# The gate of the first mixture of experts moved into the program of its dense experts

### Which function is being tuned?

```python
def _moe(t, gate_w, gate_b, mlp1_w, mlp1_b, mlp2_w, mlp2_b):
    T = t.shape[0]
    logits = t @ gate_w + gate_b
    top_v, top_i = jax.lax.top_k(logits, K)
    probs = jax.nn.softmax(top_v, axis=-1)
    w = jnp.zeros((T, E), t.dtype).at[jnp.arange(T)[:, None], top_i].set(probs)

    def body(acc, ew):
        w1, b1, w2, b2, we = ew
        h = _swiglu(t @ w1 + b1)
        y = h @ w2 + b2
        return (acc + we[:, None] * y, None)
    acc0 = jnp.zeros((T, t.shape[1]), t.dtype)
    acc, _ = jax.lax.scan(body, acc0, (mlp1_w, mlp1_b, mlp2_w, mlp2_b, w.T))
    return acc
```

### What does the change do?

The function `gate` is gone as a block of its own. Its steps stand in the block of the experts: TensorE makes the logits (into PSUM bank 6), then the first two up tiles, turns the gates (into bank 7), makes two more up tiles, and then the products with the second biases (banks 6 and 7). VectorE does the gates ahead of its first expert step, with fewer waits between independent steps; it copies the turned gates out behind the second up tile and adds the bias products to the residual behind the fourth. The expert's first bias load and the weight loads are issued in this one block, too. The sizes of all products are unchanged.

```diff
-def gate(c, layer, gates, top, given, residual=False):
...
 def experts_0(c, given):
...
-    BH, BY = 0, 4
+    BH, BY, BG = 0, 4, 6
...
         gates = sb("gates", [P, B, E])
-        gate(c, "f0", gates, 2, given, residual=True)
...
+            @block.gpsimd
+            def _(pool):
+                pool.iota(lane_i[:], pattern=[[1, E]], base=0, channel_multiplier=0).then_inc(lanes, 1)
+
             @block.scalar
...
+                act.wait_ge(shifted, 1)
+                act.activation(ex[:], less[:], ACT.Exp).then_inc(ex_ready, 1)
                 act.wait_ge(b1_ready, 16)
                 before_loop(up, down)
...
                     dve.scalar_tensor_tensor(h[:, q], lin[:, q], 1.0, gated[:, q], ALU.add, ALU.mult).then_inc(h_ready, 1)
+                    if isinstance(e, int) and s == 1:
+                        dve.wait_ge(gt_ready, 1)
+                        dve.tensor_copy(gt[:], c.psum[0:E, BG + 1, 0:T]).then_inc(gt_out, 1)
+                    if isinstance(e, int) and s == 3:
+                        dve.wait_ge(gy_ready, 1)
+                        own.step(dve.tensor_tensor(c.x[:], c.x[:], c.psum[:, BG:BG + 2, :], ALU.add))
...
+                own = c.dve_chain
+                dve.wait_ge(given.ready, 16 * len(given.loads))
+                own.step(dve.tensor_copy(gw_hi[:], given.gw[:]))
+                dve.tensor_tensor(gw_lo[:], given.gw[:], gw_hi[:].bitcast(F32), ALU.subtract).then_inc(gw_ready, 1)
+                dve.wait_ge(lanes, 1)
+                own.done(dve.tensor_copy(lane[:], lane_i[:]))
+                own.done(dve.tensor_tensor(c.x[:], c.x[:], c.a[:], ALU.add))
+                own.wait()
+                dve.wait_ge(logits, 1)
+                for b in range(B):
+                    own.done(dve.tensor_tensor(logit[:, b, :], c.psum[:, BG, b * E:(b + 1) * E], given.gb[:], ALU.add))
+                own.wait()
+                for b in range(B):
+                    own.done(dve.max(best[:, b, :], logit[:, b, :]))
+                own.wait()
+                for b in range(B):
+                    own.done(dve.tensor_scalar(less[:, b, :], best[:, b, :], best[:, b, 0:1], None, ALU.subtract))
+                    own.done(dve.max_index(where[:, b, :], best[:, b, :], logit[:, b, :]))
+                own.wait()
+                dve.sem_inc(shifted, 1)
...
+                own.step(dve.tensor_tensor(gates[:], gates[:], second[:], ALU.add))
+                dve.sem_inc(g_ready, 1)
                 dve.wait_ge(b1_ready, 16)
                 before_loop(up, down)
...
                     mm.then_inc(c.w_used, 1)
+                    if isinstance(e, int) and s == 1:
+                        pe.wait_ge(g_ready, 1)
+                        for b in range(B):
+                            x = pe.transpose(c.psum[0:E, BG + 1, b * P:(b + 1) * P], gates[:, b, :], c.ident[:])
+                        x.then_inc(gt_ready, 1)
+                    if isinstance(e, int) and s == 3:
+                        pe.wait_ge(gt_out, 1)
+                        for b in range(B):
+                            mm = pe.matmul(c.psum[:, BG + b, :], gt[:, b * P:(b + 1) * P], given.b2[:], start=True, stop=True)
+                        mm.then_inc(gy_ready, 1)
...
+                pe.wait_ge(gw_ready, 1)
+                for b in range(B):
+                    cols = slice(b * P, (b + 1) * P)
+                    for k in range(KC):
+                        mm = three_passes(pe, c.psum[:, BG, b * E:(b + 1) * E], (c.xt_hi[:, k, cols], c.xt_lo[:, k, cols]),
+                                          (gw_hi[:, k, :], gw_lo[:, k, :]), k == 0, k == KC - 1)
+                mm.then_inc(logits, 1)
                 before_loop(up, down)
```

More of the change, by code:

```diff
@@ L1153, in __init__, with experts_0 @@
             self.loads.append((self.gb[:], c.dram[f"{layer}_gate_b"].partition_broadcast(P), self.ready))
-def gate(c, layer, gates, top, given, residual=False):
+def experts_0(c, given):
     nc = c.nc
+    W1, W2 = 4, 2
+    PER = W1 + W2
+    BH, BY, BG = 0, 4, 6
+    LIMIT, ALPHA = 7.0, 1.702
     with ExitStack() as ctx:
         def sb(name, shape, dt=F32):
-            return ctx.enter_context(nc.sbuf_tensor(f"{layer}_{name}", shape, dt))
+            return ctx.enter_context(nc.sbuf_tensor(f"f0_{name}", shape, dt))
         def sem(name):
-            return c.layer_sem(f"{layer}_{name}")
+            return c.layer_sem(f"f0_{name}")
+        gates = sb("gates", [P, B, E])
         gw_hi = sb("gw_hi", [P, KC, E], F32R)
@@ L1180, in gate @@
         gt = sb("gt", [E, T])
-        gw, gb, b2s = given.gw, given.gb, given.b2
         lanes, logits, shifted, ex_ready = sem("lanes"), sem("logits"), sem("shifted"), sem("ex_ready")
[L1183 to L1252, removed]
@@ L1255, in experts_0 @@
[L1255 to L1262, removed]
-    BH, BY = 0, 4
[L1264 to L1273, removed]
-        gate(c, "f0", gates, 2, given, residual=True)
+        gw_ready, g_ready, gt_ready, gt_out, gy_ready = sem("gw_ready"), sem("g_ready"), sem("gt_ready"), sem("gt_out"), sem("gy_ready")
@@ L1397, in down @@
                         dve.wait_ge(y_out, e * B + B)
+                own = c.dve_chain
[18 more added lines that the diff above has]
+                dve.sem_inc(shifted, 1)
+                own.step(dve.tensor_copy(wheref[:], where[:]))
+                dve.wait_ge(ex_ready, 1)
+                own.step(dve.tensor_reduce(total[:], ex[:, :, 0:2], AX.X, ALU.add))
+                own.step(dve.reciprocal(prob[:, :, 0], total[:]))
+                own.step(dve.tensor_tensor(prob[:, :, 1], prob[:, :, 0], ex[:, :, 1], ALU.mult))
+                for b in range(B):
+                    own.done(dve.tensor_scalar(gates[:, b, :], lane[:], wheref[:, b, 0:1], prob[:, b, 0:1],
+                                               ALU.is_equal, ALU.mult))
+                    own.done(dve.tensor_scalar(second[:, b, :], lane[:], wheref[:, b, 1:2], prob[:, b, 1:2],
+                                               ALU.is_equal, ALU.mult))
+                own.wait()
+                own.step(dve.tensor_tensor(gates[:], gates[:], second[:], ALU.add))
+                dve.sem_inc(g_ready, 1)
                 dve.wait_ge(b1_ready, 16)
```

### What does the profiler show before the change?

The page is one execution under the profiler, slowest core; times in us unless marked ns, Lnnn a source line. Parts: engine busy times, 40 slices in busy tenths (PEclk is TensorE's granted clock), DMA queues, the critical chain, the costliest instruction groups (busy, mean ns, idle before and its releaser), DMA issues. The chain is left out here.

```text
span 2043.4 us, 37272 instructions
## 1 busy us (share of the span) xinstructions
PE 1830.6 (90%) x15780; PEld 1612.0 (79%) x15780; DVE 1307.7 (64%) x1637; ACT 908.0 (44%) x1340; POOL 182.5 (9%) x100
## 2 busy tenths in 40 slices
PE   4999999999956995999997998998699898889887
PEld 4888888888845875999996877887599886677775
DVE  5666667666557845878783436435578545687774
ACT  3343433343226432555552236226333444577764
POOL 0232222232210000000000000000200000000011
PEclk8999999999978996999997999999799998899998
DMA  5200000000021342555543100100255304587763
GB/s 211 94 22 22 12 22 12 22 15 8 1 98 73 124 165 81 190 185 185 185 164 110 40 22 13 42 11 3 88 170 180 124 1 153 178 288 263 273 256 125
DMA packets 38658, 216.28 MB, mean 106 GB/s; under 512 B 5344, under 2 KB 5600, under 8 KB 14832
## 3 DMA queue, kind: packets, MB, share of 16 engines
q1 hardware_dynamic: 37360, 205.76, 29.0%
q0 software_dynamic: 1152, 8.39, 1.1%
HBM read 213.61 MB, written 0.52 MB: 105 GB/s over the span
## 5 line engine op out<-in xcount | busy, mean ns | idle before, releaser
L149 DVE TENSOR_TENSOR w_lo<-raw,w_hi 128x2048 fp32r<-128x2048 f32 x116 | 264.6, 2291 | 101.8 <-ACT w_hi L141 95.4
L141 ACT CAST w_hi<-raw 128x2048 fp32r<-128x2048 f32 x114 | 216.1, 1908 | 214.8 <-PE psum L164 122.3
L162 PE MATMUL psum<-xt_hi,w_hi 128*128 128x256 f32 x848 | 247.7, 292 | 21.6 <-DVE w_lo L149 9.3
L163 PE MATMUL psum<-xt_lo,w_hi 128*128 128x256 f32 x848 | 244.6, 288 | 0.0
L164 PE MATMUL psum<-xt_hi,w_lo 128*128 128x256 f32 x848 | 244.3, 288 | 0.0
L162 PEld LDWEIGHTS psum<-xt_hi,w_hi 128*128 128x128 f32 x848 | 167.7, 198 | 25.5 <-issue 11.9
L163 PEld LDWEIGHTS psum<-xt_lo,w_hi 128*128 128x128 f32 x848 | 167.8, 198 | 0.3
L164 PEld LDWEIGHTS psum<-xt_hi,w_lo 128*128 128x128 f32 x848 | 167.4, 197 | 0.0
L1655 DVE TENSOR_REDUCE at_mx<-psum 128x2 f32<-128x512 f32 x128 | 79.6, 686 | 135.0 <-PE psum L1755 135.0
L162 PE MATMUL psum<-x_ct_hi,x_wk_hi 128*128 128x256 f32 x512 | 148.3, 290 | 4.2 <-DVE x_ct_lo L629 4.2
L163 PE MATMUL psum<-x_ct_lo,x_wk_hi 128*128 128x256 f32 x512 | 144.7, 283 | 0.0
(11 more groups left out here) (345 smaller groups left out, 4574.5 us busy)
## 6 DMA issues: line engine op xcount, KB each, us to landing
raw<-in_weights SPq DMA_DIRECT2D x174, 1024.0 KB, 4.9
x_raw<-in_ctx SPq DMA_DIRECT2D x32, 512.0 KB, 3.7
a_bv<-in_a_bv SPq DMA_DIRECT2D x1, 2048.0 KB, 7.2
x_cos<-in_cos SPq DMA_DIRECT2D x1, 1024.0 KB, 6.5
x_sin<-in_sin SPq DMA_DIRECT2D x1, 1024.0 KB, 8.6
residual<-in_x SPq DMA_DIRECT2D x1, 512.0 KB, 3.8
x_bias<-in_x_bo SPq DMA_DIRECT2D x2, 256.0 KB, 7.9
a_bias<-in_a_bo SPq DMA_DIRECT2D x2, 256.0 KB, 6.6
```

Of the source, the lines that this page charges most:

```text
L141: act.copy(to, self.raw[:, first % RAW]).then_inc(self.hi_ready, 1)
L149: dve.tensor_tensor(to, self.raw[:, first % RAW], hi.bitcast(F32), ALU.subtract)\
L162: pe.matmul(out, lhs[0], rhs[0], start=first, stop=False)
L163: pe.matmul(out, lhs[0], rhs[1], start=False, stop=False)
```

### How long did it take before?

| what | value |
|---|---|
| median of 3 executions | 2045.94 us (2045.42 to 2047.9) |
| the profiled execution, its own time | 2045.11 us |
| its span in the profile | 2043.4 us |
| mean granted TensorE clock (1 is the full clock) | 0.952 |
| busy TensorE matmul / weight load | 1830.6 us (90%) / 1612.0 us (79%) |
| busy VectorE | 1307.7 us (64%) |
| busy ScalarE | 908.0 us (44%) |

### Did it help?

The edit hardly moved the run time (-0.45%).

The changed kernel takes 2037.16 us (median of 6, 2034.57 to 2040.13), the kernel before 2045.85 us (median of 6, 2045.32 to 2047.9): 8.7 us less, a ratio of 0.9955 with a 95% interval of 0.9942 to 0.9968. The profiled execution of the changed kernel took 2040.13 us itself, with a span of 2038.4 us.

What follows compares the result with a forecast made beforehand. TensorE was taken to bound the stage: 11.5 us of earlier start less 2.2 us for turns and bias products, clock term zero, net 9.3 us; 2045.94 - 9.3 = 2036.6 us, 8 times in 10 between 2033.5 and 2039.8 us.

Steps and rivals of the forecast that it cites:

- TensorE bounds the stage: Gate and expert stage: TensorE has no idle time from 806 to 840 us, so a shift of its start reaches the end.
- The size of the earlier start: First up projection starts right behind the logits, at about 787.1 us in place of 798.65: 11.5 us less.
- The gates would be ready long before TensorE asks: Gates ready near 792 us at the latest, asked for behind the second up tile near 801 us; TensorE does not wait.
- The turns of the gates and the bias products in TensorE's stream at the full clock: Within the up projections: 0.59 + 3.78 us at the half clock become about 2.2 us, which come back as cost.
- VectorE's copy and sum: Inside the stage: VectorE gets a 0.4 us copy and a 1.2 us sum, which fit its slack.
- The clock term: At the first up projections: full clock again 4.7 us behind the first one, so zero; up to 2 us either way.
- The way to a slower kernel: Half clock through the first four up projections: some 20 us more, about 2057 us; thought unlikely, slower by over 0.2% 0.02.

### Why was the prediction right, and where its sum was off?

The main cause of the measured 8.7 us is that TensorE no longer stands idle under the gate: the first up projection starts 0.21 us behind the start of the last logit product, where it had started 11.82 us behind it. With the gate put back ahead of the up projections inside the one block, the kernel took 2043.43 us, against 2037.18 for the changed kernel and 2047.55 for the one before on the same chip. So 6.3 of 10.4 us come from working under the gate's chain. The other 4.1 us stay without it: 1.9 us from VectorE's sum and the barrier that no longer hold back the up projections, 1.3 us from the shorter chain of the gates, and some 1 us from a faster expert loop (below).

The stage is counted here from the first logit product to the last expert's sum into the residual.

Point by point:

- That TensorE bounds the stage, so that an earlier start passes through to the end: right. It is busy 11 of 11, 14 of 14 and 20 of 20 us over 795 to 840 us, and the stage is 9.9 us shorter (281.5 against 291.4 us).
- The size of the earlier start, 11.5 us: measured 11.6 us.
- The gates would be ready long before TensorE asks: right, 792.3 against 801.6 us.
- The turns of the gates and the bias products in TensorE's stream at the full clock, 2.2 us: measured 0.14 + 1.91 = 2.05 us. VectorE's copy and sum cost TensorE no idle time.
- The clock term, put at zero by taking the clock's rise 4.7 us behind the first up projection as before: this is the term that was mis-sized. It is two terms that happened to leave little, within the 2 us allowed in either direction. The clock rose 2.8 us behind the first up projection, and the first two up tiles took 12.8 us in place of 13.7: 0.8 us gained. And it fell to half for 3.4 us behind the bias products, which with slower starts around them cost 1.7 us. With these products and their sum left out there was no fall, and the kernel took 3.5 us less, more than the 1.9 us of their own.
- The way to a slower kernel was priced with work that takes twice as long at the half clock: too much. Up products start 0.213 us apart at the half level and 0.120 us at the full one, 1.8 times.
- Missed altogether: the expert loop got shorter. Between the sums of the first and the last expert it was 1072.65 - 846.93 = 225.7 us before and 1064.50 - 839.74 = 224.8 us after, 0.96 us less, in both traces of the changed kernel and also with the gate put back ahead of the up projections. The third up tile of the first expert got faster in the same way, 5.54 us in place of 5.76.

The stage's sum: 11.6 - 2.05 + 0.8 - 1.7 + 0.96 + 0.2 = 9.8 us, against 9.9 measured. The forecast was 9.3 us. That it came so near is in part luck: the fall behind the bias products, the earlier rise and the faster loop were not in it, and nearly cancel. The times gave 8.7 us in the first comparison and 10.4 us in the second. The changed kernel took the same in both (2037.16 and 2037.18 us), and the kernel before did not (2045.85 and 2047.55 us). Traces of one kernel differ outside the stage, where the change does nothing, along with the granted clock there: two of the changed kernel have the same stage of 281.5 us and spans of 2038.4 and 2034.9 us, two of the kernel before stages of 291.4 and 291.5 us and spans of 2043.4 and 2044.8 us. That this is also what parts the two comparisons is likely and not shown.

The strongest way to a slower kernel, a clock that stays at half through the first four up tiles, did not come: the full clock was there after 2.8 to 6.0 us in every trace. The fall that came lay at another place, behind a step that was only costed by its own length.

### What carries over to other kernels?

A short scalar chain (here the gates) that nobody needs for a while belongs beside the bulk work, not ahead of it: let the bounding engine start the work whose inputs are ready, and give it the chain's result where it is certain to be done. Merging two blocks is worth something by itself, since the last small step of one (here a 1.2 us sum) and its barrier no longer hold back the next: here 1.9 us. And a narrow product put into the middle of a dense stream must be priced with what the granted clock does behind it: here 1.9 us of products with 8 rows cost 3.5 us.

### What did the runs show of the hardware?

The clock fell with TensorE busy without a break in the trace (whose ends of products are modelled). Behind 1.9 us of bias products (two products of 8 rows by 512 columns, four records of the trace), between dense products of 128 rows, the granted clock went from 1.00 to 0.50 for 3.4 us, in both traces of the changed kernel, and not when they were left out. The Trainium skill, page "TensorE: Matmul & The Clock Gate", Part 1, gives an idle stretch as what takes the clock back to its half level; here TensorE was busy 2.50 of 2.50 us ahead of the fall and 3.40 of 3.40 us behind it, so by the measurement the clock can go back without an idle stretch. Whether the few rows do it stayed open: with the same products padded to 128 rows no fall came in two traces, but the clock had also risen at another place.

The rise came 2.8, 2.8, 2.9, 4.5, 4.7, 4.9, 5.8 and 6.0 us behind the first up projection in eight traces. In three pairs of traces of one kernel the two agreed within 0.2 us; between two kernels with the same TensorE stream up to there, a start 0.2 us later went with a rise 3.4 us later. The same page says under "What's actually happening" that the point of transition depends on where the first product happens to land; these traces agree with that. It puts the scatter from run to run at 500 ns to either side; between these kernels the spread was 3.2 us, and it was worth 1.4 us of time (12.8 and 14.2 us for the first two up tiles), which nobody had aimed at.

Weight loads of one buffer changed their speed with no change to their code. These are the loads for the up projections from the third split buffer in the loop, first in the kernel before and then in the changed one (busy us, mean ns):

```profile
L163 PEld LDWEIGHTS psum<-xt_lo,f_third_hi 128*128 128x128 f32 x62 | 11.9, 192 | 0.1
```

```profile
L163 PEld LDWEIGHTS psum<-xt_lo,f_third_hi 128*128 128x128 f32 x64 | 12.0, 188 | 0.2
```

192 ns became 188, and the matmuls that they feed went from 283 to 276 ns, also in the kernel with the gate put back ahead of the up projections. The up tile from this buffer took 5.45 us in place of 5.75. A down tile went the other way, 5.61 us in place of 5.47; its products, before and then changed:

```profile
L162 PE MATMUL psum<-w_hi,f_h_hi 128*128 128x512 f32 x32 | 12.5, 391 | 0.0
```

```profile
L162 PE MATMUL psum<-w_hi,f_h_hi 128*128 128x512 f32 x32 | 12.7, 396 | 0.0
```

Together that gives the 33.80 us between two experts' sums, in place of 33.96. The gate's small tensors now live as long as the experts' and so push the buffers behind them to other addresses in SBUF; that this is the reason was only argued, not tried.
